# Sixteen full tiles of a mixture-of-experts layer get a table of their own, built from five of eight batches

### What does the change do?

- **A first table.** When batches 0 to 4 are counted, `full_counts` (PE, DVE, in batch 6) and `full_table` (DVE, 14 small operations in the first window of batch 7) list 16 tiles that are full by then. `turn_full_table` (PE) and `keep_full_table` (DVE) write it out in batch 7's third window.
- **Those tiles run first.** `full_tiles` on PE, ACT, DVE and SP is a written-out list of four groups, in which the routing of batch 7 stands between the tiles' steps. SP waits only for the scatters of three batches of parity 0 and two of parity 1. `keep_busy` goes here. ACT's list has gelus, then `route(0, 7)` (Exp) and the Exp of the decay matrix, then gelus again.
- **The second table.** `tile_table(0)` subtracts the tiles taken; it is made after tile 3's halves. The loops run from group 4 on, after the tails and all scatters.
- **POOL's list**: the 16 scatters of batch 6 (with `rstd_of_y` after the sixth, before after the fourth), stores of group 0, 8 scatters of batch 7, stores of group 1, 8 scatters, stores from group 2 on.
- **SP's list**: the tails stand after the rows of group 2 and its numbers, before the rows of group 3. Their 16 addresses are read in two loads of eight, not one by one. The second layer's tails are read so too.
- **late_weights** moves from DVE to POOL, behind the third scatter of each batch of the linear block.
- Buffers of the attention and the tiles are laid out anew, so that the tiles' do not lie on those still used.

```diff
@@ PE @@
+                def full_tiles():
+                    pe.wait_ge(table_kept[0], 1)
+                    load_experts(pe, regs, 0)
+                    es = experts_in(pe, 0, regs)
+                    weighted(*last_of, 2)
+                    weighted(*last_of, 3)
+                    pe.wait_ge(lo_done, CHUNKS_0)
+                    hidden(0, 0, 0, es[0])
+                    project_out(B - 1, 1)
+                    hidden(1, 1, 0, es[1])
+                    tile(0, 0, es)
+                    turn_x1(0, B - 1, xbank)
+                    pe.wait_ge(y_ready, B)
+                    tile(0, 1, es)
+                    logits(0, B - 1, rt_lg)
+                    tile(0, 2, es)
+                    load_experts(pe, regs, RING)
+                    ranks(0, B - 1, rank_ps)
+                    tile(0, 3, es)
...
+                    tile_counts(0)
+                    tile(1, 0, es)
+                    turn_table(0)
+                    tile(1, 1, es)
...
@@ SP @@
+                def full_tiles():
+                    sp.wait_ge(table_kept[0], 1)
+                    sp.wait_ge(scattered[0], 16 * T * K0 * 3)
+                    sp.wait_ge(scattered[1], 16 * T * K0 * 2)
+                    rows = rows_of(0, 2 * RING)
+                    for u in range(RING):
+                        rows_at(0, rows[u], u)
+                    sp.wait_ge(lo_done, CHUNKS_0)
+                    load_weights(0)
+                    group(1)
+                    rows = rows_of(RING, 3 * RING)
+                    for u in range(RING):
+                        rows_at(2, rows[u + RING], u)
+                    for u in range(RING):
+                        numbers_before(2, rows, u)
+                    load_weights(2)
+                    fill_tails(0)
+                    for u in range(RING):
+                        rows_at(3, rows[u + 2 * RING], u)
+                    load_weights(3)
+                    for u in range(RING):
+                        numbers_before(3, rows[RING:], u)
+                    all_rows_in(0)
+                    sp.wait_ge(table_kept[0], 2)
...
@@ POOL, store_tiles @@
+                if n == 0:
+                    group(0)
+                    pool.wait_ge(slots_ready[0], B)
+                    pool.wait_ge(x1_spread, B)
+                    apart(pool)
+                    for t in range(2):
+                        scatter(0, 1, t, range(K0))
+                    group(1)
+                    for t in range(2, T):
+                        scatter(0, 1, t, range(K0))
...
@@ DVE @@
+                def full_tiles():
+                    steps_of = Chain(dve, tile_step[0])
+                    residual(B - 1)
+                    split(steps_of, 0, 0)
+                    residual_stats(B - 1)
+                    split(steps_of, 0, 1)
+                    normalise(B - 1, B // 2 - 1, 1)
+                    low_rows(B - 1, 1)
+                    split(steps_of, 0, 2)
+                    take_logits(0, B - 1)
+                    choose(0)
+                    mark(0)
+                    split(steps_of, 0, 3)
+                    weigh(0, B - 1, 1)
+                    take_ranks(0, B - 1, rank_ps)
+                    place(0, B - 1, 1)
+                    tile_table(0)
...
@@ DVE @@
+            def keep_full_table():
+                dve.wait_ge(table_turned[0], 1)
+                dve.tensor_copy(etab[0:1, 0:NA], avbank[0:1, A_EXPERT:A_EXPERT + NA])
+                dve.tensor_copy(table[0:1, 0:NA], avbank[0:1, A_ROW:A_ROW + NA]).then_inc(table_kept[0], 1)
```

More of the change, by code:

```diff
@@ L485, in _, with table_rows, all_rows_in @@
                     sp.dma_start(w_raw[:, k, :], w_all[:, bass.ds((2 * c + k) * CH, CH)]).then_inc(raw_in[k], 16)
+            def table_rows(n, src, first, count):
+                _, values = nc.values_load_multi_w_load_instructions(
+                    src[0:1, bass.ds(first, count)], engines=(mybir.EngineType.SP,), min_val=0,
+                    max_val=experts[n] * REGION - TILE,
+                    skip_runtime_bounds_check_because="the tables hold rows of this layer's regions")
+                return values
             def fill_tails(n):
                 sp.wait_ge(tails_ready[n], 1)
[L489 to L492, removed]
+                for first in range(0, experts[n], 8):
+                    for row in table_rows(n, tails, first, 8):
+                        sp.dma_start(xs[n][bass.ds(row, TILE), :].rearrange("(p s) d -> p s d", s=S2),
+                                     tail_rows[:, :, 0:ROW[n]].bitcast(U32)).then_inc(tails_stored[n], 16)
+            def all_rows_in(n):
                 sp.wait_ge(tails_stored[n], 16 * experts[n])
@@ L500, in rows_of @@
                 def rows_of(first, count):
[L501 to L505, removed]
+                    return table_rows(n, table, first, count)
                 def load_rows(row, u):
@@ L539, in group @@
                         if not first:
[L540 to L544, removed]
+                            numbers_before(g, rows, u)
+                        rows_at(g, rows[u + (0 if first else RING)], u)
                     if n == 0:
                         load_weights(g)
-                sp.wait_ge(table_kept[n], 1)
-                more = over_tiles(sp, n, group, head=2)
+                def full_tiles():
[22 more added lines that the diff above has]
+                    sp.wait_ge(table_kept[0], 2)
+                    more = more_groups(sp, 0)
+                    with sp.Fori(GA, more + 1) as g:
+                        group(g)
+                    return more
+                if n == 0:
+                    more = full_tiles()
+                else:
+                    fill_tails(1)
+                    all_rows_in(1)
+                    sp.wait_ge(table_kept[n], 1)
+                    more = over_tiles(sp, n, group, head=2)
                 rows = rows_of(RING * more, RING)
@@ L704, in linear_body @@
                     rstd_of_y(B + b + 3)
+                late_weights(b, par)
                 if prev:
@@ L983, in expert_tiles @@
+                if n == 0:
+                    more = full_tiles()
+                else:
+                    dve.wait_ge(table_kept[n], 1)
+                    more = over_tiles(dve, n, group)
                 dve.wait_ge(split_done[n], 2 * RING * more + 2 * RING)
@@ L1128, in body @@
                             split_half(b + 1, 1)
+                        else:
+                            full_table()
                     if not nxt and w > 0:
```

372 lines of the change are left out of this document (247 added, 125 removed).

### What did one profiled run look like?

The page is one execution under the profiler, slowest core; times in us unless marked ns, Lnnn a source line. Parts: engine busy times, 40 slices in busy tenths (PEclk is TensorE's granted clock), DMA queues, the critical chain, the costliest instruction groups (busy, mean ns, idle before and its releaser), DMA issues.

```text
span 943.3 us, 35191 instructions
## 1 busy us (share of the span) xinstructions
PE 731.6 (78%) x11713; PEld 589.0 (62%) x11723; DVE 648.6 (69%) x1883; ACT 526.4 (56%) x1326; POOL 519.3 (55%) x531
## 2 busy tenths in 40 slices
PE   2889889788988307999999998467686399999910
PEld 1456666566666205999999997245454189999910
DVE  4357687587776604877777786589987367777745
ACT  1456456455655304676777765367442177777724
POOL 2022377485676663777777677126666634445445
PEclk9599999899999657999999999679778599999965
DMA  7111121122122153544444442514311233222235
GB/s 202 33 48 29 40 75 59 46 73 63 56 81 63 43 138 88 105 103 104 108 112 109 106 112 59 201 62 131 104 39 47 93 70 67 67 57 56 51 110 175
DMA packets 138302, 79.81 MB, mean 85 GB/s; under 512 B 104418, under 2 KB 118921, under 8 KB 138208
## 3 DMA queue, kind: packets, MB, share of 16 engines
q1 hardware_dynamic: 124320, 51.80, 22.5%
q0 software_dynamic: 13312, 25.34, 8.5%
q10 hardware_dynamic: 576, 1.34, 0.5%
HBM read 33.16 MB, written 32.67 MB: 70 GB/s over the span
## 4 chain that ended last, share of the span: by engine, by line
PE 61%; DVE 17%; issue 8%; POOL 5%; DMA 3%; ACT 3%; SPq 2%; DVEq 0%; POOLq 0%; ACTq 0%
PE avbank L1776 8%; PE proj L1776 8%; PE avbank L1629 4%; POOL xs L670 4%; PE s L1755 3%; PE s L1756 3%; PE s L1757 3%; PE t L1757 3%; PE t L1756 3%; PE t L1755 3%; PE t L1616 2%; DVE rden L840 2%; DVE nm L820 2%; PE s L1579 2%; PE t L1829 2%
## 5 line engine op out<-in xcount | busy, mean ns | idle before, releaser
L730 POOL DMA_INDIRECT yt<-ysb,to_now x224 | 234.9, 1049 | 154.5 <-issue 74.4
L670 POOL DMA_INDIRECT xs<-x1p,sidx x192 | 189.2, 986 | 115.9 <-ACT prob L1281 54.1
L962 DVE CAST h_hi<-act_out 128x512 bf16<-128x512 f32 x152 | 64.8, 426 | 72.6 <-ACT act_out L1384 67.1
L963 DVE TENSOR_TENSOR h_lo<-act_out,h_hi 128x512 bf16<-128x512 f32 x152 | 105.5, 694 | 5.2
L1281 ACT ACTIVATE prob<-t 128x384 f32<-128x384 f32 (+1 forms) x160 | 73.1, 510 | 41.2 <-PE t L1616 41.2
L1776 PE MATMUL avbank<-w_hi,h_hi 128*128 x448 | 80.9, 220 | 1.4 <-DVE h_lo L963 1.4
L1755 PE MATMUL s<-xt,w_hi 128*128 128x256 bf16 x296 | 81.3, 275 | 0.0
L1776 PE MATMUL proj<-w_hi,h_hi 128*128 x448 | 80.7, 220 | 0.8 <-DVE h_lo L978 0.5
L1756 PE MATMUL s<-xt,w_hi 128*128 128x256 bf16 x296 | 81.2, 274 | 0.0
L1757 PE MATMUL s<-xt,w_lo 128*128 128x256 bf16 x296 | 81.0, 274 | 0.0
L1755 PE MATMUL t<-xt,w_hi 128*128 128x256 bf16 x296 | 80.7, 273 | 0.0
(11 more groups left out here) (241 smaller groups left out, 2062.1 us busy)
## 6 DMA issues: line engine op xcount, KB each, us to landing
w_raw<-w_all SPq DMA_DIRECT2D x59, 256.0 KB
gat<-yt SPq DMA_DIRECT2D x7, 1024.0 KB, 5.6
gat<-yt SPq DMA_DIRECT2D x10, 512.0 KB, 4.4
yt<-ysb,to_now POOLq DMA_INDIRECT x224
xs<-x1p,sidx POOLq DMA_INDIRECT x192, 2.4
xs<-tail_rows SPq DMA_DIRECT2D x16, 129.0 KB, 4.2
xt<-xs SPq DMA_TRANSPOSE x112
out<-ow SPq DMA_DIRECT2D x7, 256.0 KB, 4.6
```

Source lines behind the costliest of these rows:

```text
L670: pool.indirect_dma_start(out=xs[n][:, :], out_offset=bass.IndirectOffsetOnAxis(sidx[:, par, at:at + 1], 0), in_=x1p[:, par, t, k, 0:ROW[n ...
L730: pool.indirect_dma_start(out=yt[n][:, :], out_offset=bass.IndirectOffsetOnAxis(to_now[:, u, s, 0:1], 0), in_=ysb[:, u, s, :], in_offset=N ...
L962: ch.link(dve.tensor_copy(h_hi[:, par, c, :], act_out[:, par, c, :]))
L963: dve.tensor_tensor(h_lo[:, par, c, :], act_out[:, par, c, :], h_hi[:, par, c, :], ALU.subtract).then_inc(split_done[n], 1)
```

### How long did it take before?

| | us |
|---|---|
| median of 3 runs (lowest, highest) | 948.96 (945.51, 949.1) |
| the profiled execution | 945.37 |
| its span, first to last instruction | 943.3 |
| PE, DVE, ACT, POOL busy in the span | 731.6, 648.6, 526.4, 519.3 |

### What was expected?

PE's idle hole of some 50 us was the time to win, with POOL's undiminished list deciding what is kept: 21 us from the stage plus 1.5 from the linear block, 22.5 off, giving 926 us (917 to 939).

### Did it help?

Faster: a run takes 1.5% less time than it did.

| | before | after |
|---|---|---|
| median of 5 runs each, us | 948.58 (945.51 to 949.10) | 933.27 (931.87 to 934.34) |
| ratio, 95% interval | | 0.9849 (0.9827 to 0.9871) |
| profiled execution, time / span, us | 945.37 / 943.3 | 931.87 / 929.8 |

The account below looks back on a forecast made before the run.

Parts of the forecast that it names:

- SP's list: Early tiles: 16 tails at 0.75 us each, 12 us (9 to 21), ending near 370; tile 12's rows near 374.
- It stops, but POOL holds it anyway: At tile 12, PE wants rows at about 364 and stops, but outputs(14) needs tile 8's stores, landed at 384.9.
- Attention's end: End of attention: writing out the first table delays everything from 312.8 on by 0.8 us (0 to 1.5).
- The first table: Batch 7's first window: some 3.3 us of work fits VectorE's 3.42 us idle; costs nothing, 0.5 if it spills.
- GpSimd to group 1: POOL's list: batch 6's scatters to 335.3, group 0's stores 11.0 us, 8 scatters, 2 us idling, group 1 from 358.7.
- Rival A: Early tiles: PE's waits make tile 3 or tile 4's numbers late; 8 us more POOL idling, 934 us; chance 20%.
- Tile 16: After tile 8's stores land at 384.9, tile 16's rows are asked for; outputs(16) ends at 394.3.
- From tile 16 on: Steady tile loop: PE bounds again, 59 tiles at 2.895 us to 565.1; the stage ends 21 us earlier.
- Linear block: late_weights moved to POOL: 2.9 us saved, 1.4 lost in the last batch; net 1.5 saved (-1.5 to +2.3).
- The tie of the earlier trace rows: Linear block: POOL's rstd would end at 681.0, and x1f wants it at 681.3.
- The signs named ahead: If right: tile 8's first store near 380, outputs(16) near 394, last store near 569, stores 1.37 apart, batches 0.5 shorter.
- the signs of being wrong: POOL waiting over 6 us for ysb, scatters over 1.15, tile 12 gap over 15 us, late pace not 2.9.

Follow-up runs that it names:

- e1: Changed kernel with the 16 tail DMAs issued early, between the rows of tiles 9 and 10; 935.73 us, ratio 0.988 to the kernel before.
- e0: The changed kernel timed again, unaltered, as base of its set; 936.56 us, ratio 0.987 to the kernel before.
- e2: Changed kernel with the linear block's late low halves back on VectorE; 939.35 us, ratio 0.989 to the kernel before.
- e11: e8 with three tails behind the rows of each of tiles 8 to 12, one behind tile 13's; 929.00 us, ratio 0.979 to the kernel before.
- e4: Changed kernel with SyncE loading numbers ahead of rows from group 2 on, tails after tile 15's rows; 936.07 us, ratio 0.989 to the kernel before.
- e9: e4 with the tails in one block behind the rows of tile 9; 935.23 us, ratio 0.987 to the kernel before.
- e8: e4 with the tails issued two at a time behind the rows of tiles 8 to 15; 929.07 us, ratio 0.981 to the kernel before.
- e6: e4 with batch 7's first 8 scatters issued a second time, into unread memory; 950.63 us, ratio 1.002 to the kernel before.
- e3: Changed kernel with both the early tails of e1 and the late halves on VectorE of e2; 937.68 us, ratio 0.989 to the kernel before.
- e7: e4 with the linear block's late low halves back on VectorE; 939.62 us, ratio 0.992 to the kernel before.

### Why was the prediction right, and where it was off?

The mechanism was right: the early tiles fill TensorE's hole, GpSimd's undiminished list of 32 scatters and 18 stores decides how much of it is kept, and TensorE is the bound again after it. The step that was mis-sized is **SP's list**: "read eight at a time I take 0.75 each, 12 us" counts only the issue of the tails, and the list leaves out the numbers of tile 8, which stand behind them. "It stops, but POOL holds it anyway" was right of the rows of tile 12, as e1 shows. Part of the agreement is luck: the first profile had the shortest waits for numbers of those in this order (3.3 us; 10.2 in e0, 10.0 in e2). By its steps:

- **Attention's end**, +0.8: S came 2.1 late in the first profile. Of it, 1.2 was lost between batches 5 and 6 (GpSimd's rstd at 200.35 and 231.59, before at 200.51 and 230.51), in a stretch that took 30.0 us in ten of the twelve profiles e0 to e11 and in the kernel before, and 31.2 in this one and the other two; so it is no cost of the change. What the first table costs is seen from batch 7's rstd to S: 14.8 us before, 15.0 to 15.1 in five later profiles, 15.9 in the first after, up to 17.5. So 0.2 at best and 1.1 here, and the forecast of 0.8 lies between.
- **The first table** itself is free, as forecast: it ended at 293.2 and the next division waited 0.21 us where it had waited 3.42.
- **GpSimd to group 1**: stores of group 0 from 337.08 (forecast 335.3), of group 1 from 358.66 (358.7). The 2 us set aside for idling weren't needed here, though 3.5 were lost at that very place in e0, and the eight stores of a group took 10.5 us, not 11.0; both made up for errors the other way. Rival A's mechanism, late work of TensorE or VectorE, didn't appear: GpSimd waited 0.6 us for results in all.
- **The tails.** Issue took 13.3 us (forecast 12). But I had costed them by SyncE's time alone, and only for the rows. Their transfer keeps the share above 0.9 from 360 to 378, and the rows of tile 12 take 7.2 us (TensorE 378.7, forecast 374). The numbers of tile 8, which I hadn't placed at all, come 3.3 us after GpSimd is free (6.7 in e0): asked for too late, as reckoned above, and then slow to land (2.99 us, 4.21 in e0). The store of tile 10 took 4.2 us instead of 2.1, by the chain of waits, but that was at 389, with the share at 0.29 to 0.65, so the burst doesn't explain it:

```profile
388.92 4.20 DMA yt<-ysb,to_now
```

  The Trainium skill has this rule in "Perfetto Trace Analysis", section "What 'DMA-bound' means": slices on an issuing sequencer's track are descriptor generation and not data movement, and the DMA engines are a bound of their own. This case agrees: in e4 the issue of the last tail ended at 385.7 and it landed at 393.6. The forecast took reading the addresses eight at a time for a gain; it brought the tails from 1.3 to 0.8 us apart, and the share from at most 0.65 to 1.2, but whether this cost time isn't shown, since no run reads them one by one. What is shown: e4 against the changed kernel, that numbers ahead of the tails take GpSimd's wait away (E-S 64.4); e9, that behind the block they land late though asked for in time; e8, that the same tails dealt out cost 9 us less at tile 16 than in e4.
- **Tile 16**: 399.0, forecast 394.3. Of the 4.7, 1.3 is S, 1.0 lies before tile 8's store (3.3 waited there, the rest saved on idling and stores) and 2.4 behind it, where the store of tile 10 landed 2 us late, without a cause that was found.
- **From tile 16 on**: 2.937 us a tile instead of 2.895, 2.5 us in all. The first six tiles took 3.14 each (before 2.85), the 53 after them 2.914 (before 2.903): 1.5 of the loss is in the entry to the loop, where TensorE was idle for 0.9 of 18.8 us and for none before, and its cause wasn't followed further; the other 1.0 is the 2.895 of the forecast, which had the quick first tiles of before in its mean.
- **Linear block**: forecast -1.5, the profile +0.5. Three of four batches are no shorter: GpSimd's rstd starts 15.91, 15.88, 16.64 and 16.09 us apart, before 15.76, 15.92, 16.52 and 16.90. From the last of these to the last scatter it is 45.8 us instead of 44.8, near the 1.4 that the forecast had for the last batch. The tie of the earlier trace rows fell to GpSimd: its rstd ends at 651.02, and VectorE's x1f starts at 651.34, behind it. Over 14 profiles the gain may still be there, as said above.

```profile
649.83 1.19 POOL L740 TENSOR_TENSOR rstd<-ve,cf 128x4 f32<-128x4 f32 x1
```
```profile
651.34 1.12 DVE L1193 TENSOR_SCALAR x1f<-y,mv,rstd 128x128 f32<-128x128 f32 x4
```

- **The signs named ahead**: tile 8's first store at 382.4 (forecast 380), tile 16 at 399.0 (394), the last store at 575.5 (569), the stores from tile 8 to tile 40 1.40 apart (1.37), the linear block's batches hardly shorter (0.5 us each); of the signs of being wrong none came: the gap at tile 12 was 7.2 us, the scatters' mean 1.02, the pace after tile 22 2.914.

The shortfall against 22.5 in the first profile adds up: 1.3 at S, 3.4 from S to T, 2.5 from T to the last result, 2.0 in the linear block, 9.2, less 0.2 as the last store followed a little closer; 13.5 were measured, so 9.0 were missing. In e0 S to T alone missed 9.5.

Not tried: fewer scatters beside the early tiles, since the tiles need the rows, the changed kernel with the tails' addresses read one by one, and a kernel before with the tails alone read eight at a time. Open are also the entry to the loop, why e6 rose by 14.6 and not 10.6, and whether the late halves gain anything.

### What carries over to other kernels?

Cost a DMA three times: the time to issue it, the bytes against what the queues move at that moment, and whatever is asked for behind it. Work that was free in an idle stretch (here 2.1 MB of filler rows) can hold up others when the stretch is filled. In one block it cost some 6 to 9 us here, wherever the block stood; dealt out between the urgent loads, three a tile, it left the engine that sets the pace without a wait. When one engine's written-out list sets the pace, list for each entry what it waits for, and see that nothing large stands ahead of that in another queue.

### What did the runs show of the hardware?

- Under the burst the DMA share stood at 1.14 and 1.21 while the rate was 178 and 128 GB/s, where it had been 190 at a share of 0.93; transposed loads ran in the last of these stretches, so the mix differs. Nearer alike are tails beside GpSimd's DMAs alone: e4 moved 151 GB/s at a share of 1.20 (shown above), and the kernel before, with the tails 1.3 us apart, 143 at 0.54, so twice the share moved hardly more:

```profile
342.00:348.00 6.00, 0.00 (x0) 0.00 (x0) 0.00 (x0) 0.00 (x0) 4.47 (x6) 0.50 0.54 143
```

  Behind the block a transposed load took 7.2 us in the changed kernel where one took 2.6 in e4 once the tails had landed, a load of numbers 7.3 (e1) instead of some 1.8, and the stores of tile 8 in e4 7.0 instead of 2.1 to 2.5; the tails themselves took 6.7 in the median (max 8.4) in e4, and 4.2 (max 5.0) before.
- Beside VectorE's sums over `gat` in the linear block (L1142) a scatter took up to 2.01 us where 0.96 is the rule (1.03, 2.01 and 1.28 in one batch); before, the longest there was 1.35, and with the late halves back on VectorE, in e2, e3 and e7, it was 1.35 again. With them on GpSimd the scatter starts together with the first of these sums, before 0.7 us into it:

```profile
652.37 1.22 DVE L1142 SCALAR_TENSOR_TENSOR gat<-gat 128x1024 f32<-128x1024 f32 x1
```
```profile
652.41 2.01 POOL L721 DMA_INDIRECT xs<-x1p,sidx  x1 [0.30 <-issue]
```

- A change of ScalarE's function table amid the tiles took 1.28 us twice, the next operation began 0.2 us and at once after it, and GpSimd, whose list sets the pace, had no wait there:

```profile
329.25 1.28 ACT L1497 ACT_TABLE_LOAD   x1
...
333.99 1.28 ACT L1525 ACT_TABLE_LOAD   x1
```

- Attention, the same work in the changed kernel and its variants, ended (by S) at 313.5 to 319.8 us in 13 profiles; a difference of 2 us between kernels is not read off one profile.
